# First attention of a four-layer kernel: hi/lo one-pass products, turned rows streamed from memory, single refilled buffers, projections close to their use

## The edit

- Products with Wq, Wk, Wv and Wo split both operands into a part rounded to F32R and its rest and add three one-pass products. Splitting: ScalarE copies the rounded part, VectorE subtracts.
- Turned rows (hi and lo) are kept in DRAM and brought back a block of 512 at a time, into two slots; a third slot takes the blocks of batch 1 as they are made, and later contexts.
- Values are projected for all four groups at once, stored, and loaded per group.
- q, k, v and bias rows have one buffer, refilled by quarters as they come free; projections of q and k are scheduled between the step at which their place is free and that of their use.
- All four bias rows are made at the start. The last four outputs are multiplied in the score banks.

```diff
+            def triple(dst, left, right, start, stop):
+                (l_hi, l_lo), (r_hi, r_lo) = left, right
+                nc.tensor.matmul(dst, l_hi, r_hi, start=start, stop=False)
+                nc.tensor.matmul(dst, l_hi, r_lo, start=False, stop=False)
+                return nc.tensor.matmul(dst, l_lo, r_hi, start=False, stop=stop)
...
                 if kind == "project":
-                    if c < 2:
-                        last = nc.tensor.matmul(ps, wg[:, c, q, :], xnT[:, q, d * QW:(d + 1) * QW],
-                                                start=(q == 0), stop=(q == C - 1))
-                    else:
-                        at = d * QW + q * P
-                        for k in range(C):
-                            last = nc.tensor.matmul(ps[:, q * P:(q + 1) * P], xnT[:, k, at:at + P], wg[:, 2, k, :],
-                                                    start=(k == 0), stop=(k == C - 1))
+                    if q == 0:
+                        if d == 0:
+                            pe.wait_ge(w_lo_done, 2 * a + c + 1)
+                        if a:
+                            pe.wait_ge(xT_in[d % 2], load_no(a, d))
+                        else:
+                            pe.wait_ge(shared_taken, number["turn", 0, QUAD * d + QUAD - 1, 0] + 1)
+                    last = triple(ps, (w_hi[:, c, q, :], w_lo[:, c, q, :]), (xT_hi[:, d % 2, q, :], xT_lo[:, d % 2, q, :]),
+                                  q == 0, q == C - 1)
...
+                elif kind == "value":
+                    last = triple(ps, (xT_hi[:, slot, q, cols], xT_lo[:, slot, q, cols]), (wide_hi[:, q, :], wide_lo[:, q, :]),
+                                  q == 0, q == C - 1)
...
+            def load_xT(G, j):
+                before = (G, j - 2) if j >= 2 else (G - 1, j + 2)
+                sp.wait_ge(shared_full, last_of(*before) + 1)
+                if before[0] == 0:
+                    sp.wait_ge(xT_stored[before[1]], 32)
+                sp.wait_ge(xT_stored[G // GROUPS * QB + j], 32)
+                for d, a in zip(xT_d, (xT_hi, xT_lo)):
+                    sp.dma_start(a[:, j % 2].bitcast(F32), d[G // GROUPS, j]).then_inc(xT_in[j % 2], 16)
...
+    lines = [[], [], []]
+    for G in range(1, NG):
+        for j in range(QB):
+            lines[0].append((("project", G, 0, j), last_unit[(G - 1) * QB + j], unit_no[G, j, 0] - 3))
+            lines[0].append((("project", G, 1, j), unit_no[G - 1, QB - 1, QUAD * j + QUAD - 1],
+                             unit_no[G, j, QUAD * j] - 3))
...
+                nc.vector.tensor_tensor(inverse[:], ps_c[:, Q % 2, :], inverse[:], ALU.mult).then_inc(evicted, 1)
...
+                nc.vector.tensor_copy(ctx_hi[:], inverse[:]).then_inc(ctx_hi_done, 1)
...
+                nc.vector.tensor_tensor(ctx_lo[:], inverse[:], ctx_hi[:].bitcast(F32), ALU.subtract).then_inc(ctx_done, 1)
...
-            turn(0)
-            for i in range(LN_IT):
-                if i + 1 < LN_IT:
-                    turn(i + 1)
-                for kind in range(3):
-                    for q in range(4):
-                        piece(3 * i + kind, q)
-            scores(0)
-            for u in range(STEPS):
+            for u in range(-LEAD, STEPS):
                 for n, q in pieces_at[u]:
                     piece(n, q)
-                if u + 1 < NU:
+                if 0 <= u + 1 < NU:
                     scores(u + 1)
                 if 2 <= u < NU + 2:
                     values(u - 2)
+            pe.wait_ge(tail_in, 2 * 16)
+            pe.wait_ge(tanh_done, NU)
...
+                    triple(ps_s[:, j, :], (xT_hi[:, 0, g, cols], xT_lo[:, 0, g, cols]), wide(g), g == 0, False)
```

More of the change, by code:

```diff
@@ L96, in attention_a @@
     sums_past = [sums_no[u + 1] if units[u][2] == 0 else sums_no[u] for u in range(NU)]
[L99 to L107, removed]
-    due = sorted(last_unit)
[L109 to L157, removed]
@@ new lines, in attention_a @@
+    lines = [[], [], []]
[4 more added lines that the diff above has]
+                             unit_no[G, j, QUAD * j] - 3))
+    makes = [(kind, 1, QUAD * j + i, 0) for j in range(QB) for kind in ("turn", "value") for i in range(QUAD)]
+    first, final = PER_G + 2, 3 * PER_G + 14
@@ new lines, in attention_a @@
+    for n, item in enumerate(makes):
+        lines[1].append((item, PER_G - 4, first + (final - first) * n // len(makes)))
+    for t in range(NT):
+        lines[2].append((("output", 0, t, 0), last_unit[of_context(0, t)] + 12, NG // 2 * PER_G + 12 + t * 7))
+    for t in range(NT - LAST):
+        ready = last_unit[of_context(1, t)] + 11
+        lines[2].append((("output", 1, t, 0), ready, min(ready + 3 + 2 * (t % QUAD), STEPS - 5)))
+    HORIZON, MOST = 36, 1.95
+    cost_of = {"project": 0.7, "value": 0.7, "output": 0.7, "turn": 0.5}
@@ new lines, in attention_a, with begin @@
+    pieces_of = lambda item: 1 if item[0] in ("turn", "sums") else 4
+    whole = lambda item: pieces_of(item) * cost_of[item[0]]
+    width = lambda u: 0.24 + 0.00175 * 4 * (QW - left_of(u)) if u < NU else 1.0
+    room = lambda a, b: sum(width(u) for u in range(max(a, 0), b))
+    items, pieces_at, done_at, load = [], defaultdict(list), {}, defaultdict(float)
+    def begin(item, u):
+        each = 2 if u >= 0 else 4
+        for q in range(pieces_of(item)):
+            pieces_at[u + q // each].append((len(items), q))
+            load[u + q // each] += cost_of.get(item[0], 0.0)
+        done_at[len(items)] = u + (pieces_of(item) - 1) // each
+        items.append(item)
@@ new lines, in attention_a @@
+    due = sorted(last_unit)
+    credit = 0.0
+    for u in range(-LEAD, STEPS):
+        while due and last_unit[due[0]] + 3 <= u:
+            begin(("sums", due.pop(0), 0, 0), u)
+        for item in sorted(fixed[u], key=pieces_of):
+            begin(item, u)
+        waiting = sorted((entry for line in lines for entry in line), key=lambda entry: entry[2])
+        rate = sum(whole(item) for item, soon, by in waiting if by < u + HORIZON) / max(room(u, min(u + HORIZON, STEPS)), 1.0)
+        work = 0.0
+        for item, soon, by in waiting:
+            if soon <= u:
+                work += whole(item)
+                rate = max(rate, work / max(room(u, by), 0.5))
+        credit = min(credit + rate * width(u), 2.9) if u >= 0 else 0.0
+        while u > max(fixed) - 8 and credit > 0.6 and not fixed[u] and not fixed[u + 1]:
+            ready = sorted((line[0][2], n) for n, line in enumerate(lines) if line and line[0][1] <= u)
+            ready = [n for by, n in ready if load[u] + min(pieces_of(lines[n][0][0]), 2) * cost_of[lines[n][0][0][0]] < MOST]
+            if not ready or done_at[len(items) - 1] > u:
+                break
+            item = lines[ready[0]].pop(0)[0]
+            begin(item, u)
+            credit -= whole(item)
@@ L160, in attention_a @@
+    assert not due and not any(lines)
+    assert all(done_at[n] <= done_at[n + 1] for n in range(len(items) - 1))
     number = {item: n for n, item in enumerate(items)}
-    first_at = {pieces[0]: u for u in sorted(pieces_at, reverse=True) for pieces in pieces_at[u] if pieces[1] == 0}
+    first_at = {entry[0]: u for u in sorted(pieces_at, reverse=True) for entry in pieces_at[u] if entry[1] == 0}
+    done = lambda *item: done_at[number[item]]
     takes_at = defaultdict(list)
@@ new lines, in attention_a @@
+    assert tiles == valued_tiles == [(b, t) for b in range(B) for t in range(NT)]
+    turn_step = [first_at[number["turn", b, t, 0]] for b, t in tiles]
+    outputs = [item[1:3] for item in items if item[0] == "output"]
+    assert outputs == [(b, t) for b in range(B) for t in range(NT)][:-LAST]
+    output_step = [first_at[number["output", b, t, 0]] for b, t in outputs]
+    shown = outputs + [(B - 1, t) for t in range(NT - LAST, NT)]
+    split_step = {(G, kind): done("project", G - 1, kind, QB - 1) + 1 if G else -12
+                  for G in range(NG) for kind in range(2)}
@@ new lines, in attention_a @@
+    for G, kind in split_step:
+        assert first_at[number["project", G, kind, 0]] > split_step[G, kind]
+    last_of = lambda G, j: max(number["value", 0, QUAD * j + QUAD - 1, 0] if G == 0 else 0,
+                               number["project", G, 0, j], number["project", G, 1, j])
+    load_step = {(G, j): max(done_at[last_of(*((G, j - 2) if j >= 2 else (G - 1, j + 2)))] + 1,
+                             done("turn", G // GROUPS, QUAD * j + QUAD - 1, 0) + 3)
+                 for G in range(1, NG) for j in range(QB)}
@@ new lines, in attention_a @@
+    wide_step = [done("value", B - 1, NT - 1, 0) + 6, done("value", B - 1, NT - 1, 0) + 12]
+    context_step = [max(step - 6, evict_step[of_context(b, t)] + 3,
+                        done("output", *outputs[y - NC], 0) + 1 if y >= NC else wide_step[0])
+                    for y, ((b, t), step) in enumerate(zip(outputs, output_step))]
```

(167 more changed lines are left out.)

513 lines of the change are left out of this document (258 added, 255 removed).

## What the kernel has to compute

```python
q = split(hidden_states @ Wq.T + bq)      # 16 heads of 32; hidden_states is layernorm(x)
k = split(hidden_states @ Wk.T + bk)
v = split(hidden_states @ Wv.T + bv)
scores = jnp.einsum('bhsd,bhtd->bhst', q, k)
scores = (scores + alibi_slopes[:, None, None] * rel) / math.sqrt(HD)
scores = 30.0 * jnp.tanh(scores / 30.0)
scores = jnp.where(causal[None, None], scores, -jnp.inf)
ctx = jnp.einsum('bhst,bhtd->bhsd', jax.nn.softmax(scores, axis=-1), v)
return ctx.transpose(0, 2, 1, 3).reshape(Bn, t, D) @ Wo.T + bo
```

## The kernel as it stood

| what | value |
|---|---|
| time, median of 3 | 2268.34 us (2267.05 to 2272.65) |
| profiled execution, its own time | 2268.49 us |
| its span, mean granted clock | 2266.7 us, 0.907 |
| busy in the span: TensorE, VectorE, ScalarE, GpSimd | 1900.6, 1369.0, 1259.4, 287.4 us |
| first and last 10 us slice with tanh or exp | 80 to 90 us, 1300 to 1310 us |
| 800 to 1000 us: busy TensorE, VectorE, ScalarE | 193.64, 143.46, 163.46 us |
| 1310 to 1340 us: busy TensorE | 0.63 + 8.55 + 7.49 us |
| 1340 to 1350 us: busy TensorE, GpSimd | 0.00, 1.99 us |

### Profiler output for the unedited kernel

How to read it: one execution, slowest core, us unless ns; L and a number is a source line. 1 busy time by engine, 2 the same in 40 slices (tenths; PEclk the granted TensorE clock), 3 DMA queues, 4 the chain that set the end, 5 groups by cost and what they waited for, 6 DMA issues and landing times. The chain is left out here.

```text
span 2266.7 us, 28703 instructions
## 1 busy us (share of the span) xinstructions
PE 1900.6 (84%) x11472; PEld 923.5 (41%) x11472; DVE 1369.0 (60%) x2081; ACT 1259.4 (56%) x1075; POOL 287.4 (13%) x257
## 2 busy tenths in 40 slices
PE   5899999998899999999989937598389999666980
PEld 4433333333333333333422215344168888543440
DVE  3387777878767677777678748522265555484220
ACT  3489899896678887887888804143122222131430
POOL 0000000000000000000000001376300000013762
PEclk9899999998999999999999977688599999877885
DMA  5000001011002111111003249377611110493877
GB/s 211 33 11 20 28 10 38 11 33 61 28 10 75 34 56 36 36 61 57 28 6 98 75 159 286 121 152 119 133 65 56 56 57 28 145 307 91 146 111 191
DMA packets 110901, 185.87 MB, mean 82 GB/s; under 512 B 10672, under 2 KB 40752, under 8 KB 110384
## 3 DMA queue, kind: packets, MB, share of 16 engines
q1 hardware_dynamic: 90800, 139.98, 18.8%
q0 software_dynamic: 19968, 44.05, 10.9%
HBM read 112.17 MB, written 80.22 MB: 85 GB/s over the span
## 5 line engine op out<-in xcount | busy, mean ns | idle before, releaser
L393 ACT ACTIVATE aa_probs<-aa_ps_scores 128x2048 f32<-128x2048 f32 (+1 forms) x320 | 518.5, 1620 | 231.8 <-PE aa_ps_scores L645 224.2
L529 DVE TENSOR_TENSOR aa_total<-aa_total,aa_probs 128x2048 f32<-128x2048 f32 (+3 forms) x256 | 488.0, 1906 | 119.0 <-ACT aa_probs L399 110.2
L399 ACT ACTIVATE aa_probs<-aa_probs 128x2048 f32<-128x2048 f32 (+1 forms) x320 | 527.5, 1649 | 0.0
L641 PE MATMUL aa_ps_scores<-aa_qk 32*128 32x512 f32 (+3 forms) x2560 | 331.8, 588 | 50.8 <-ACT aa_probs L393 50.7
L661 PE MATMUL aa_ps_context<-aa_probs,aa_v 128*32 128x512 f32 (+3 forms) x2560 | 303.1, 546 | 9.1 <-DVE aa_probs L512 8.9
L591 PE MATMUL aa_ps_shared<-aa_xnT,aa_wg 128*128 128x512 f32 x512 | 263.0, 630 | 15.0 <-DVE aa_xnT L455 12.1
L641 PEld LDWEIGHTS aa_ps_scores<-aa_qk 32*128 32x128 f32 x2560 | 102.4, 187 | 262.1 <-ACT aa_probs L393 179.1
L591 PEld LDWEIGHTS aa_ps_shared<-aa_xnT,aa_wg 128*128 128x128 f32 x512 | 86.8, 192 | 158.2 <-issue 139.4
L871 POOL DMA_INDIRECT x<-f_res,f_row_of x96 | 141.6, 1475 | 70.7 <-DMA x<-f_res,f_row_of 41.9
L596 PEld LDWEIGHTS aa_ps_shared<-aa_wg,aa_xnT 128*128 128x128 f32 x1024 | 122.1, 193 | 61.2 <-issue 57.4
L618 PE MATMUL aa_ps_shared<-aa_wo,aa_ctx_in 128*128 128x512 f32 x256 | 128.1, 623 | 12.5 <-DMA aa_ctx_in<-contexts 12.0
(11 more groups left out here) (152 smaller groups left out, 2278.0 us busy)
## 6 DMA issues: line engine op xcount, KB each, us to landing
f_x_in<-x SPq DMA_DIRECT2D x16, 1024.0 KB, 8.3
xn<-f_xn SPq DMA_DIRECT2D x16, 1024.0 KB, 6.7
aa_x_one<-in_x SPq DMA_DIRECT2D x48, 256.0 KB, 2.7
contexts<-aa_ctx_out SPq DMA_DIRECT2D x32, 256.0 KB, 2.2
aa_ctx_in<-contexts SPq DMA_DIRECT2D x32, 256.0 KB, 3.6
x<-aa_y_one SPq DMA_DIRECT2D x32, 256.0 KB, 2.5
ab_x<-x SPq DMA_DIRECT2D x16, 512.0 KB, 4.0
x<-ab_total SPq DMA_DIRECT2D x32, 256.0 KB, 2.0
```

The lines of the kernel that those rows point to most:

```text
L393: nc.scalar.activation(probs[:, u % RP, :, left:], ps_s[:, :, left:], ACT.Tanh, scale=1.0 / (SQRT_HD * CAPPED)).then_inc(tanh_done, 1)
L399: nc.scalar.activation(at, at, ACT.Exp, scale=CAPPED).then_inc(exp_done, 1)
L529: nc.vector.tensor_tensor(acc[:, :, left:], before[:, :, left:], probs[:, u % RP, :, left:], ALU.add).then_inc(summed, 1)
L641: nc.tensor.matmul(ps_s[:, h, left:], qk[rows, G % 2, 1, keys], qk[rows, G % 2, 0, queries], start=True, stop=False)
```

## Timing with the edit

Faster: a run takes 3.2% less time than it did.

| what | before | after |
|---|---|---|
| time, median | 2269.7 us | 2196.74 us (2194.33 to 2199.12) |
| ratio, 95% interval | | 0.968 (0.9668 to 0.9693) |
| profiled span | 2266.7 us | 2192.5 us |
| first tanh, last tanh, first load of the next layer | 87.6, 1302.6, 1342.6 us | 63.9, 1245.0, 1269.0 us |
| data moved by DMA | 185.87 MB | 294.41 MB |

The kernel is 3.2% faster, 73 us, where 150 were forecast. The three marks in the third row split it: 23.7 us came off the start, 33.9 off the 320 tiles, 16.0 off the end; together 73.6. Behind the first attention nothing changed.

What follows compares the result with a forecast made beforehand. TensorE and ScalarE were taken to bound each other in the first attention, with ScalarE setting the pace after the change. Tiles -112, start -43, moved work +20, end -15 sum to -150 us: 2118 us, range 2070 to 2170.

Steps and rivals of the forecast that it cites:

- 20 back: First 40 tiles of the first attention: turned rows and projections moved there make them limited by TensorE, costing 20 us.
- TensorE's saving: First attention: 526 us of four-pass products become 1536 one-pass products at 0.22 us, 338 us; up to 188 us off TensorE.
- The two small terms: Added work: ScalarE some 30 more copies, about 20 us; VectorE splits of weights, contexts and turned rows, about 55 us.
- One rate of 3.45 us for all 320 tiles: First attention's tiles: 3.45 us each instead of 3.80, 1104 us where 1216 stood, 112 us less.
- ScalarE then sets the pace: First attention's tiles: ScalarE, with 1046 us of tanh and exp, sets the pace, so not all of TensorE's saving shows.
- The start: Before the first tanh: scores begin after a quarter of turned rows and projections, at about 45 us instead of 88, 43 less.
- The end: After the last exp: last outputs finish in the free score banks, 15 us less of the 40 us there.
- The rival, 28 reloads of 2 MB that stop TensorE: Turned rows refetched, about 10 us a load; if TensorE stood still, 280 us on top, 2398 us; slower given 0.05.

## Looking back

### Why the prediction was right in direction and wrong in size

The tiles of the first attention run in eight groups of 40, numbered 0 to 7 here. Of the 150 us forecast 73 came. By the traces 76 us fell short: 41 for the work moved into groups 0 to 2, 17 for the rate of the tiles and 19 for the start; the end was 1 us better than forecast.

**What made the kernel faster.** The one-pass products did: with one four-pass product put back in their place, and all else kept, the kernel took 0.9938 of the time before in place of 0.968. So they are worth 58 us of the 73. The rest of the change is worth 14 us net: by the traces its start is 22 us shorter and its end 13 us, and the tiles are 21 us longer (1235.8 us with the four-pass products, 1215.0 before).

**The step that failed most: "20 back" for the work moved into the first tiles.** It was 61 us: groups 0, 1 and 2 grew by 28, 14 and 19 us. I priced the projections of the first group as TensorE's work alone. That amount of work is the smaller part: with two thirds of the products left out these three groups were still 50 us longer than three of the others, where they had been 59 longer. They carry turned rows, and most of the values of all groups. A row needs VectorE, TensorE, ScalarE and VectorE in turn, and each has other work ahead of it. In the change ten of the 120 steps of these groups (a step is the time from one tanh to the next) last 5.8 to 11.4 us, and they hold 45 of the 60 us by which the groups exceed the same steps of groups 3 to 6. In eight of the ten TensorE waits 1.8 us or more for VectorE. At the longest of them it waited twice, had worked 1.74 us in 5.9, and then 5.4 us passed at a granted clock of 0.53; that step took 11.4 us. In the other two steps there is no such wait.

With the steps re-laid, so that none started a third item in the two shared banks or a product of a row turned in the same step, and the work unchanged, the kernel took 11 us less and these groups 15 us less, and that step lasted 6.6 us: so much is shown to be the price of such handoffs. Normalising two steps earlier took 9 us off by the ratio, of which its trace shows 4. Moving a copy of the turned row from ScalarE to VectorE changed nothing that can be told, and it gave VectorE more work, so it decides nothing. The re-laid steps and the earlier rows together took 19 of the 61 us off these groups (480 to 460 us), and 7 us off the kernel. What makes up the other 42 is open in its parts: five steps of 5.7 to 9.6 us are left, with 16 us, and the rest is spread. Work of VectorE and ScalarE that these groups have in excess (126 us of VectorE's time in each, 113 to 117 in the others) is the rival, and no run took it away.

**TensorE's saving: 188 us forecast, 102 measured in its busy time.** With the four-pass product put back TensorE was busy for 1882.4 us, against 1798.2; so 84 us are the products', and 18 came with the rest of the change. This term was mis-sized from both ends. The 526 us of the old products were sums of the busy time of three groups, and records of TensorE overlap: a one-pass product is busy for 0.40 us, and the next starts 0.23 us behind it. Counted from start to start, a four-pass product of 512 columns takes 0.86 us, not the 1.03 us that 263 us for 256 products gave. The old value products of 128 columns leave two records 0.11 us apart, 0.22 us each. Together the old products are 384 x 0.86 + 512 x 0.22 = 443 us, and the new ones 1536 x 0.233 = 358 us, not 338: 85 us less. The 0.206 us read from the second attention was busy time over all its records, short ones of 128 columns among them; its products of 512 columns start 0.23 us apart too. The Trainium skill, Perfetto Trace Analysis, section Identifying the Most-Contended Engine, says that matmul busy time is not a good measure of how close TensorE is to its peak, since its instructions are pipelined; the trace agrees that it is no price, 1.03 us by busy time and 0.86 from start to start. The Trainium skill, FP8 and Floating Point Precision, section TensorE Precision Notes, says that true fp32 makes 4 passes; the trace comes near it, 0.86 / 0.233 = 3.7 times a one-pass product. The two small terms were right: ScalarE gained 17 us of work for 20 forecast, VectorE 57 for 55.

**One rate of 3.45 us for all 320 tiles, 112 us less than before.** Without the 61 us of the moved work the tiles took 1120 us, 3.50 each, against 1104: this step missed by 17 us. It was near partly by luck, as it rested on a saving of TensorE of 188 us. And it was a mean over tiles that had never had one rate. Before, groups 0 to 2 ran at 139 to 140 us, 3.49 us a tile, with next to nothing to give, and only groups 3 to 6 were long, 155 to 184 us. Groups 3 to 7 lost 94.7 us. The forecast rate is that of the very best group of the change, 138.3 us. With two of the three products left out the last five groups still took 135 us, 3.37 a tile.

**"ScalarE then sets the pace".** Half right. In a step without extra products ScalarE sets it: 3.57 us from tanh to tanh. In a step with two pieces it does not: 4.20 us with four-pass products, 3.87 with three one-pass ones, 3.56 with one. There is one set of score banks, so TensorE must lay pieces, scores and values between two tanhs, and what it has free in an empty step cannot be used in a full one. That is how 80% of TensorE's saving in the tiles (54.7 of 68.4 us) reached the end, though both engines seem to have slack on the mean.

**The start: 43 us forecast, 24 measured.** The first tanh came at 63.9 us, not at 45. I counted a quarter of the work on TensorE and left out the data. The products are not what is late: with two thirds of them left out the first tanh came at 65.0 us. ScalarE and VectorE in the first 64 us waited for:

```profile
ACT L485 <- DMA aa_probs<-in_key_pattern: 15.8, 1, 15.8
```

```profile
DVE aa_v_out L608 <- DMA values<-aa_v_out: 9.9, 1, 9.9
```

The bias rows wait for 2 MB of patterns, and all that ScalarE does behind them waits too. Later a buffer for values is free only when its store has landed, and that was issued right behind 2 MB of turned rows; the rows, TensorE and the first scores wait behind VectorE. That second wait alone ends at 53.8 us. Both are read from the trace; no run took them away, so what each costs is not shown.

**The end: 15 forecast, 16.0 measured.** From the last tanh to the next layer's first load it is 24.0 us where it was 40.0. With the four-pass products put back it is 27.4, so 3 of the 16 are the one-pass products', which I had not counted here. The hit is in part luck. The share of the score banks was not tried alone.

**The rival, 28 reloads of 2 MB that stop TensorE.** It did not come. DMA moved 109 MB more, but among all waits of TensorE between the first tanh and the last no DMA stands; the longest sums are

```profile
PE aa_ps_scores L800 <- ACT aa_probs L519: 74.2, 79, 1.7
PE aa_ps_shared L759 <- DVE aa_rows L574: 11.8, 7, 3.8
PE aa_ps_context L822 <- DVE aa_probs L644: 11.3, 10, 2.0
```

### What to carry to other kernels

Before a rate is assumed for a long stage, cut the stage into its repeats: three of eight stretches here had next to nothing to give at the forecast rate, and most of what the tiles fell short by landed in these. Then cut a repeat into its steps: ten steps of 120 held 45 of 60 us. Price a product from the starts of records that follow each other, not from the busy time of its group. Where engines meet in every step through one buffer, what counts is the fullest step, not the mean, and an item that several engines must handle in turn costs more than its work; no item should need what another engine does only in the next step.

### What the runs showed that I had not expected

Waits of TensorE of some 2 us each, in a stretch in which it had worked 1.74 of 5.9 us, were followed by 5.4 us at a granted clock of 0.53. So short waits cost a second time. Conversely, leaving out two thirds of the products lowered the granted clock of the first group from 0.98 to 0.93, so that less work was done at a slower rate. The 54.7 us that four-pass products cost in the tiles were spread over all groups, 5 to 9 us in each, also where TensorE was idle for 14 to 20 us.
